# Gated cross-attention in one fused kernel: the second score half narrowed from 296 to 294 columns, and its keys placed by two copies a batch

## The chip, the cores and the metric

The kernel runs on one core of one Trainium2 chip. The metric is the device time of one execution in microseconds (us), lower is better. Three timed executions of the kernel before took 401.82, 402.68 and 400.99 us; their median is 401.82 us.

## The reference

For 16 batches of 512 query rows (width 512) and 77 keys each (width 512), in float32:

```python
qp = q @ Wq + bq;  kp = k @ Wk + bk;  vp = v @ Wv + bv      # k and v are both ctx
w  = softmax(einsum('bqd,bkd->bqk', qp, kp) / sqrt(512))
x  = einsum('bqk,bkd->bqd', w, vp)
gate = concatenate((qp, x), -1) @ Wg + bg
out = x * mask[..., None] * sigmoid(gate) + q
```

The mask is all ones, and no key is masked out.

## The kernel before

**Operands.** Every float32 factor of a large product is kept as a high part (rounded to the fp32r type) and a low part (the rest), and each product is three matmuls: high by high, high by low, low by high (PRODUCTS, L45). The query projection is folded away: a prologue computes, per batch, a matrix `mt` of width 78 (77 keys and one pad column, SK) that gives the scores straight from x, and a matrix `wqg` of width 512 that gives x's share of the gate straight from x.

**The main product.** For a batch, both lie side by side in one tile `ws[b % 2]`, with the free dimensions (high/low, chunk c of 4, half h of 2, 296 columns). HN = 296 is HK + 1 + 256: 39 key columns (HK), one unused column, and 256 columns of `wqg`. So half 0 holds keys 0 to 38 and half 1 keys 39 to 76 and the pad column. A step n (64 of them, NT) is one tile of 128 query rows. `main(n, chunks)` (L413) issues, for each chunk, each of the three products and each half, one matmul of 296 columns (L430): 24 a step, 1536 in all. Half 0 goes to one PSUM bank and half 1 to the next; even steps use banks 4 and 5, odd steps banks 0 and 1.

**The step loop.** TensorE's order (L480 to L490) is: main chunks 0 and 1 of step n; `attend(n - 2)`, four matmuls of 512 columns (L457, L458, L463, L464); main chunk 2; the transpose of the probabilities of step n - 1 (L443); main chunk 3. VectorE reads the scores out of the two banks (L755: columns 0 to 38 of each, times the scale, plus a bias row, into `sc`, 78 wide), takes the minimum over the first 77 (L758), adds the gate's parts (L779) and does the final product and sum (L787, L801). ScalarE copies the 256 gate columns of each half out of PSUM (L576, columns 40 to 295), makes the exponentials from the first 77 columns of `sc` (L585, L587), and the tanh (L608). It also splits the next batch's x^T chunks into high parts (L616), whose low parts GpSimd makes (L833, called from `xT_lo_of`).

**Placing the keys.** `mt` for all batches is made in the prologue. `place_mt(b)` (L840) copies batch b's 78 columns for both parts and four chunks into `ws[b % 2]` on GpSimd, one instruction of 624 elements a partition (L844). It first waits until the last step that read this buffer is done, and its increment of `mt_placed` is what `main` waits for at chunk 0 (L418). GpSimd's loop in the main phase (L883 to L886) is: four low parts of x^T for batch b, then `place_mt(b + 1)`. `ws[0]` and `ws[1]` have columns 0 to 39 of both halves zeroed once, ahead of the first placement (L853, L878).

**The prologue** makes g = Wk Wq^T (L375), `wqg`, `mt` (matmuls of 390 and 468 columns, whose moving operand is read in runs of 78 columns out of every 80), the values and their gate product, in a fixed order of jobs (L350, called from several places). Every order here is written out by hand; there is no planner.

Of the kernel before, what the change touches and what calls it, by code (L numbers as in the profile page):

```python
# [12 lines left out]
B, L, D = 16, 512, 512  # L13
S = 77
SK = S + 1
# [4 lines left out]
SCALE = float(D) ** -0.5  # L20
# [3 lines left out]
KT = KEYS // P  # L24

HK = SK // 2
HN = HK + 1 + D // 2
MKEYS = B * SK
MBATCH = [0, 5, 10, 16]
# [56 lines left out]
def build(nc, io):  # L86
    with ExitStack() as es:
# [8 lines left out]
        psum = es.enter_context(nc.psum_tensor("psum", [P, 8, 512], F32))  # L96
        bank = [psum[:, i, :] for i in range(8)]

        main_ps, vgate_ps, attn_ps, turn_ps = [psum[:, 4:6], psum[:, 0:2]], bank[2:4], bank[6], bank[7]

        u_dram = nc.dram_tensor("u_dram", [2, D], F32, kind="Internal").ap()
        sb_dram = nc.dram_tensor("sb_dram", [SK, B], F32, kind="Internal").ap()
# [5 lines left out]
        mt = sb("mt", A0, [P, 2, C, MKEYS], F32R)  # L108
# [3 lines left out]
        ws = [sb("ws0", C0, [P, 2, C, 2, HN], F32R), sb("ws1", A0 + 2 * C * MKEYS, [P, 2, C, 2, HN], F32R)]  # L112
# [7 lines left out]
        sc = sb("sc", D0 + 8960, [P, 2, SK])  # L120
        wv = sb("wv", E0, [P, 2, C, D], F32R)
        xT = [sb("xT0", F0, [P, 2, C, L], F32R), sb("xT1", E0, [P, 2, C, L], F32R)]
# [10 lines left out]
        x_raw = sb("x_raw", G0, [P, C, L])  # L133
        sb_row = sb("sb_row", G0 + 2048, [P, 2, HK, B])

# [48 lines left out]
        ws_cleared, ws_copied, mt_placed = sem("ws_cleared"), sem("ws_copied"), sem("mt_placed")  # L184
# [161 lines left out]
        def _(pe):  # L346
# [18 lines left out]
            for c in range(C):  # L365

                for n, (s, m) in enumerate(PRODUCTS):
# [6 lines left out]
                    for cc in range(C):  # L374
                        last = pe.matmul(bank[bank_of(J["g", cc])][:, :], wkT[:, s, c, cc * P:(cc + 1) * P], wqT[:, m, c, :],  # L375
                                         start=(c == 0 and n == 0), stop=(c == C - 1 and n == 2))
                        if c == C - 1 and n == 2:
                            last.then_inc(job_done, 1)
            for k in range(C):
                ps = ps_of(("wqg", k))  # L380
                for c in range(C):
                    if k == 0:
                        pe.wait_ge(wg1_lo, c + 1)
                    last = products(ps[:, :], lambda s, c: wqT[:, s, c, k * P:(k + 1) * P], lambda s, c: wg1[:, s, c, :], (c,))
# [7 lines left out]
            for m in range(MB * C):  # L392
                k = m % C
                if m == MB * C - 1:
                    value(0)
                ps = ps_of(("mt", m))
                if m == 0:
                    pe.wait_ge(job_drained, J["g", C - 1] + 1)
                for c in range(C):
                    if m == 0:  # L400
                        pe.wait_ge(ctxT_lo, c + 1)
                    last = products(ps[:, 0:mwide(m)].rearrange("p (b k) -> p b k", k=SK), lambda s, c: g_s[:, s, c, k * P:(k + 1) * P],
                                    lambda s, c: ctxT[:, s, c, mkeys(m)].rearrange("p (b k) -> p b k", k=SP)[:, :, 0:SK], (c,))
# [9 lines left out]
            def main(n, chunks):  # L413

                b, q = n // T, slice(n % T * P, (n % T + 1) * P)
                ps = main_ps[n % 2]
                if chunks[0] == 0:
                    pe.wait_ge(mt_placed, b + 1)  # L418
                    if n == 0:
                        pe.wait_ge(job_drained, max(last_in_bank(4), last_in_bank(5)))  # L420
                    elif n == 1:
                        pe.wait_ge(job_drained, max(last_in_bank(0), last_in_bank(1)))
                    else:
                        pe.wait_ge(gx_made, n - 1)
                for c in chunks:
                    if n % T == 0:
                        pe.wait_ge(xT_lo, b * C + c + 1)
                    for s, m in PRODUCTS:
                        for h in range(2):
                            last = pe.matmul(ps[:, h, 0:HN], xT[b % 2][:, s, c, q], ws[b % 2][:, m, c, h, :],  # L430
                                             start=(c == 0 and (s, m) == PRODUCTS[0]), stop=(c == C - 1 and (s, m) == PRODUCTS[2]))
                if chunks[-1] == C - 1:
                    last.then_inc(main_done, 1)
# [32 lines left out]
            for k in range(1, KT + 1):  # L466
# [5 lines left out]
                ps = ps_of(("vg", k - 1))  # L472
                pe.wait_ge(job_drained, J["vT", k - 1] + 1)
                for c in range(C):
                    if k == 1:
                        pe.wait_ge(wg2_lo[c % 2], c // 2 + 1)
                    last = products(ps[:, :], lambda s, c: vT[(k - 1) % 2][:, s, c, :], lambda s, c: wg2[:, s, c, :], (c,))
# [15 lines left out]
        def _(act):  # L493
# [27 lines left out]
            for c in range(C):  # L521
                job_hi_of(("wqg", c), ws[0][:, HI, c, :, HK + 1:HN], bank[bank_of(J["wqg", c])].rearrange("p (h n) -> p h n", h=2))
            act.wait_ge(dots_made, DOT["wqbk", C - 1] + 1)
# [47 lines left out]
            def x_part(n):  # L571
                act.wait_ge(main_done, n + 1)
                act.wait_ge(sc_made, n + 1)
                if n >= 3:
                    act.wait_ge(tanh_made, n - 2)
                act.activation(gx[:, n % 3, :].rearrange("p (h n) -> p h n", h=2), main_ps[n % 2][:, :, HK + 1:HN], ACT.Copy).then_inc(gx_made, 1)  # L576

# [59 lines left out]
        def _(dve):  # L637
# [43 lines left out]
            for c in range(C):  # L681
                job_lo_of(("wqg", c), ws[0][:, LO, c, :, HK + 1:HN], bank[bank_of(J["wqg", c])].rearrange("p (h n) -> p h n", h=2),
                          ws[0][:, HI, c, :, HK + 1:HN])
            dve.wait_ge(brow_in, 32)
# [5 lines left out]
            for m in range(MB * C):  # L690
                k = m % C
# [6 lines left out]
                if m in (2, 3, 4, 5):  # L698
                    c = m - 2
# [3 lines left out]
                if m in (6, 7, 8, 9):  # L703
                    c = m - 6
# [42 lines left out]
            def softmax_max(n):  # L747

                b, i, t = n // T, n % 2, slice(n % T, n % T + 1)
                dve.wait_ge(main_done, n + 1)  # L750
                if n == 0:
                    dve.wait_ge(sb_in, 16)
                elif n >= 2:
                    dve.wait_ge(exp_made, 2 * (n - 1))
                dve.scalar_tensor_tensor(sc[:, i, :].rearrange("p (h k) -> p h k", h=2), main_ps[i][:, :, 0:HK], -SCALE,  # L755
                                         sb_row[:, :, :, b], ALU.mult, ALU.add).then_inc(sc_made, 1)
                dve.wait_ge(sc_made, n + 1)
                dve.tensor_reduce(negmax[:, t], sc[:, i, 0:S], AX.X, ALU.min).then_inc(negmax_made, 1)  # L758
# [71 lines left out]
        @block.gpsimd  # L830
        def _(pool):
            def lo(dst, src, hi_, made):
                pool.tensor_tensor(dst, src, f32(hi_), ALU.subtract).then_inc(made, 1)  # L833

            def xT_lo_of(b, chunks=range(C)):
                for c in chunks:
                    pool.wait_ge(xT_hi, b * C + c + 1)
                    lo(xT[b % 2][:, LO, c], x_raw[:, c], xT[b % 2][:, HI, c], xT_lo)

            def place_mt(b):  # L840

                if b >= 2:
                    pool.wait_ge(main_done, (b - 1) * T)
                pool.tensor_copy(ws[b % 2][:, :, :, :, 0:HK].rearrange("p s c h k -> p (s c) h k"),  # L844
                                 mt[:, :, :, b * SK:(b + 1) * SK].rearrange("p s c (h k) -> p (s c) h k", h=2)).then_inc(mt_placed, 1)

            pool.memset(ident[:, :], 0.0).then_inc(ident_zeroed, 1)
            pool.wait_ge(ident_zeroed, 1)
            pool.affine_select(out=ident[:, :], in_=ident[:, :], compare_op=ALU.not_equal, fill=1.0, base=0,
                               pattern=[[-1, P]], channel_multiplier=1).then_inc(ident_made, 1)  # L850
            pool.wait_ge(ident_made, 1)
            pool.wait_ge(qk_lo, 2 * C)
            pool.memset(f32(ws[0][:, :, :, :, 0:HK + 1]), 0.0).then_inc(ws_cleared, 1)  # L853
            for c in range(C):
                pool.wait_ge(wv_hi, c + 1)
                lo(wv[:, LO, c], wv_raw[:, c], wv[:, HI, c], wv_lo)
            def v_lo_of(k):
                pool.wait_ge(v_hi, k + 1)
                lo(v_st[k % 2][:, LO, 0:D], v_f[:, :], v_st[k % 2][:, HI, 0:D], v_lo)

            v_lo_of(0)
            for c in range(1, C, 2):
                pool.wait_ge(wg2_hi, c + 1)
                lo(wg2[:, LO, c], wg2_raw[:, c], wg2[:, HI, c], wg2_lo[1])
            for k in range(KT + 1):
                if 1 <= k < KT:
                    v_lo_of(k)
                if k == 3:
                    pool.wait_ge(job_drained, J["mt", MB * C - 1] + 1)
                    pool.wait_ge(ws_cleared, 1)  # L870
                    place_mt(0)
                if k in (7, 8):
                    xT_lo_of(0, range((k - 7) * C // 2, (k - 6) * C // 2))
                if k >= 1:
                    pool.wait_ge(vg_hi, k)
                    lo(v_st[(k - 1) % 2][:, LO, D:2 * D], vg_f[:, :], v_st[(k - 1) % 2][:, HI, D:2 * D], vg_lo)
            pool.wait_ge(job_done, NJ)
            pool.memset(f32(ws[1][:, :, :, :, 0:HK + 1]), 0.0).then_inc(ws_cleared, 1)  # L878
            pool.tensor_copy(ws[1][:, LO, :, :, HK + 1:HN], ws[0][:, LO, :, :, HK + 1:HN]).then_inc(ws_copied, 1)
            pool.wait_ge(ws_cleared, 2)  # L880
            pool.wait_ge(ws_copied, 2)
            place_mt(1)
            for b in range(1, B):  # L883
                xT_lo_of(b)
                if b + 1 < B:
                    place_mt(b + 1)  # L886
# [34 lines left out]
```

## Time and profile before

| | us |
|---|---|
| median of three timed executions | 401.82 (400.99 to 402.68) |
| the profiled execution's own time | 401.24 |
| its span, first to last instruction | 399.4 |
| TensorE matmuls busy in it | 391.9 |
| VectorE / ScalarE / GpSimd busy in it | 269.0 / 229.2 / 134.5 |

In the rows further down, PE is TensorE's matmuls, PEld its weight loads, DVE VectorE, ACT ScalarE, POOL GpSimd and SP the DMA queue. `L430` is line 430 of the kernel. Matmuls overlap in the pipe, so a matmul's own duration (about 300 ns at 296 columns) is longer than the distance from one to the next; the chain of waits gives that distance, as the time of a run of matmuls divided by their number. Releasers are inferred from semaphore events.

### The profile page before, as it was taken

What the parts mean: (1) busy time and instruction counts of PE and PEld (TensorE: products, weight loads), DVE (VectorE), ACT (ScalarE), POOL (GpSimd) and SP (SyncE); (2) the same over time, 40 slices, a digit from 0 to 9 for tenths busy, and PEclk for the clock granted to TensorE, in tenths of its full rate; (3) what the DMA queues carried; (4) which work ended last, traced back from release to release, by engine and by line L of the source; (5) the groups of instructions that cost most, each with busy time, mean ns of one, the idle gap of its engine ahead of it and who ended that gap; (6) DMA issues with size and microseconds to landing.
All of it is one profiled execution on the core that took longest, in us unless ns stands there. A gap on an engine that the chain in (4) does not pass through costs nothing.

```text
span 399.4 us, 7364 instructions
## 1 busy us (share of the span) xinstructions
PE 391.9 (98%) x2386; PEld 360.4 (90%) x2386; DVE 269.0 (67%) x648; ACT 229.2 (57%) x586; POOL 134.5 (34%) x115
## 2 busy tenths in 40 slices
PE   8999999999999999999999999999999999999993
PEld 5889987888899999999999999999999999999992
DVE  4787548664447767776776776776777677677676
ACT  4744233233337676676666666667666666666653
POOL 0004116544848333324333332432423333242100
PEclk9999999999999999999999999999999999999998
DMA  7995634457989988887979888797888879788122
GB/s 248 383 417 204 159 82 160 167 198 282 268 277 301 350 281 225 269 197 276 260 185 268 227 271 223 239 261 210 249 216 274 214 242 268 201 264 256 62 80 79
DMA packets 43440, 92.78 MB, mean 232 GB/s; under 512 B 5099, under 2 KB 5099, under 8 KB 42763
## 3 DMA queue, kind: packets, MB, share of 16 engines
q1 hardware_dynamic: 42539, 90.75, 74.8%
q10 hardware_dynamic: 864, 1.57, 1.1%
q8 instruction: 19, 0.31, 0.3%
q14 instruction: 18, 0.15, 0.1%
HBM read 65.03 MB, written 27.27 MB: 231 GB/s over the span
## 4 chain that ended last, share of the span: by engine, by line
PE 94%; ACT 1%; DVE 1%; DMA 1%; POOL 1%; issue 0%; DVEq 0%; ACTq 0%
PE psum L430 52%; PE psum L350 22%; PE psum L458 4%; PE psum L464 4%; PE psum L457 4%; PE psum L463 4%; PE psum L375 3%; PE psum L443 2%; PE psum L410 1%; DMA wkT_raw<-in_wkT 1%; POOL wg L833 1%; ACT tanh_sb L608 0%; DVE gx L779 0%; DVE prod_sb L787 0%; ACT wg L495 0%
## 5 line engine op out<-in xcount | busy, mean ns | idle before, releaser
L430 PE MATMUL psum<-ws,xT 128*128 128x296 f32 x1536 | 227.9, 303 | 0.0
L430 PEld LDWEIGHTS psum<-ws,xT 128*128 128x128 f32 x1536 | 219.1, 189 | 5.5
L833 POOL TENSOR_TENSOR xT<-x_raw,xT 128x512 fp32r<-128x512 f32 x64 | 82.6, 1294 | 148.1 <-ACT xT L616 148.1
L779 DVE SCALAR_TENSOR_TENSOR gx<-psum,rinv,gx 128x512 f32<-128x512 f32 x64 | 48.1, 752 | 50.4 <-PE psum L458 50.3
L608 ACT ACTIVATE tanh_sb<-gx 128x512 f32<-128x512 f32 x64 | 40.5, 633 | 53.2 <-DVE gx L779 53.2
L787 DVE SCALAR_TENSOR_TENSOR prod_sb<-tanh_sb,psum 128x512 f32<-128x512 f32 x64 | 44.0, 687 | 24.8 <-ACT tanh_sb L608 24.8
L576 ACT ACTIVATE gx<-psum 128x512 f32<-128x512 f32 x64 | 38.3, 599 | 37.8 <-DVE sc L755 37.8
L801 DVE SCALAR_TENSOR_TENSOR out_sb<-prod_sb,out_factor,x_rows 128x512 f32<-128x512 f32 x64 | 48.8, 763 | 0.3 <-issue 0.3
L616 ACT ACTIVATE xT<-x_raw 128x512 fp32r<-128x512 f32 x60 | 37.2, 621 | 1.4 <-DMA x_raw<-in_xT 1.4
L350 PE MATMUL psum<-wv,ctxT 128*128 128x512 f32 x120 | 30.0, 399 | 0.0
L350 PE MATMUL psum<-wg,vT 128*128 128x512 f32 x120 | 29.6, 393 | 0.1
L350 PE MATMUL psum<-ctxT,g_s 128*128 128x390 f32 (+1 forms) x144 | 27.9, 354 | 0.0
L350 PEld LDWEIGHTS psum<-ctxT,g_s 128*128 128x128 f32 x144 | 26.3, 188 | 1.3
L350 PEld LDWEIGHTS psum<-wg,vT 128*128 128x128 f32 x120 | 22.2, 188 | 5.7 <-POOL wg L833 0.9
L457 PE MATMUL psum<-v_ext,wT 128*128 128x512 f32 x64 | 25.3, 396 | 1.1 <-ACT wT L598 0.9
L463 PE MATMUL psum<-v_ext,wT 128*128 128x512 f32 x64 | 25.4, 397 | 0.5 <-DVE prod_sb L787 0.5
L350 PEld LDWEIGHTS psum<-wv,ctxT 128*128 128x128 f32 x120 | 21.9, 188 | 4.3
L464 PE MATMUL psum<-v_ext,wT 125*128 125x512 f32 x64 | 25.6, 399 | 0.0
L458 PE MATMUL psum<-v_ext,wT 125*128 125x512 f32 x64 | 25.2, 394 | 0.0
L833 POOL TENSOR_TENSOR v_st<-v_f,v_st 128x512 fp32r<-128x512 f32 x10 | 13.0, 1303 | 31.4 <-ACT v_st L495 31.4
L585 ACT ACTIVATE prob<-sc,negmax 128x77 f32<-128x77 f32 x64 | 22.5, 352 | 0.8 <-DVE negmax L758 0.8
L598 ACT ACTIVATE wT<-wT 32x128 fp32r<-32x128 f32 x64 | 19.7, 307 | 2.0
(78 smaller groups left out, 422.9 us busy)
## 6 DMA issues: line engine op xcount, KB each, us to landing
x_rows<-in_x SPq DMA_DIRECT2D x32, 512.0 KB, 6.3
out_y<-out_sb SPq DMA_DIRECT2D x64, 256.0 KB, 3.0
x_raw<-in_xT SPq DMA_DIRECT2D x62, 256.0 KB, 5.5
v_dram<-v_st SPq DMA_DIRECT2D x20, 512.0 KB, 3.8
v_ext<-v_dram SPq DMA_DIRECT2D x32, 320.0 KB, 5.8
v_ext<-v_dram SPq DMA_DIRECT2D x16, 192.0 KB, 6.8
ctxT_raw<-in_ctxT SPq DMA_DIRECT2D x4, 640.0 KB, 10.4
ctx_rows<-in_ctx SPq DMA_DIRECT2D x4, 640.0 KB, 5.9
```

Source lines behind the costliest of these rows:

```text
L350: last = pe.matmul(ps, lhs(s, c), rhs(m, c), start=(c == 0 and n == 0), stop=(c == C - 1 and n == 2))
L430: last = pe.matmul(ps[:, h, 0:HN], xT[b % 2][:, s, c, q], ws[b % 2][:, m, c, h, :], start=(c == 0 and (s, m) == PRODUCTS[0]), stop=(c == C ...
L457: pe.matmul(ps[:, :], wT[:, 0, q], v[:, 0, D:2 * D], start=True, stop=False)
L458: pe.matmul(ps[:, :], wT[0:K_B, 1, q], v[0:K_B, 1, D:2 * D], start=False, stop=True).then_inc(vgate_done, 1)
L463: pe.matmul(attn_ps[:, :], wT[:, 0, q], v[:, 0, 0:D], start=True, stop=False)
L464: pe.matmul(attn_ps[:, :], wT[0:K_B, 1, q], v[0:K_B, 1, 0:D], start=False, stop=True).then_inc(attn_done, 1)
L576: act.activation(gx[:, n % 3, :].rearrange("p (h n) -> p h n", h=2), main_ps[n % 2][:, :, HK + 1:HN], ACT.Copy).then_inc(gx_made, 1)
L608: act.activation(tanh_sb[:, n % 2, :], gx[:, n % 3, :], ACT.Tanh, scale=0.5).then_inc(tanh_made, 1)
L779: dve.scalar_tensor_tensor(gx[:, n % 3, :], vgate_ps[n % 2][:, :], rinv[:, n % T:n % T + 1], gx[:, n % 3, :], ALU.mult, ALU.add).then_inc( ...
L787: dve.scalar_tensor_tensor(prod_sb[:, n % 2, :], tanh_sb[:, n % 2, :], 1.0, attn_ps[:, :], ALU.add, ALU.mult).then_inc(prod_made, 1)
L801: dve.scalar_tensor_tensor(out_sb[:, t, :], prod_sb[:, n % 2, :], out_factor[:, t:t + 1], x_rows[b % 2][:, t, :], ALU.mult, ALU.add).then_ ...
L833: pool.tensor_tensor(dst, src, f32(hi_), ALU.subtract).then_inc(made, 1)
```

## The change

Half 1 of the main operand no longer has the pad column and the unused column. Its 38 keys are placed at columns 2 to 39 of the half, right ahead of the 256 gate columns, and its matmuls read columns 2 to 295 of `ws` and write columns 2 to 295 of the bank: 294 columns. Half 0 is as before. The scores are read out of PSUM through a view whose two runs of 39 start 514 elements apart instead of 512, so the last of the 78 elements is now the first gate column; it goes to `sc[..., 77]`, which neither the minimum nor the exponentials read. The placement is two copies a batch, one for each half (312 and 304 elements a partition), each of which increments `mt_placed`, and `main` waits for twice the count.

```diff
+H1 = S - HK
@@ PSUM views
+        flat = psum[:, :, :].rearrange("p i n -> p (i n)")
+        scores_ps = [flat[:, at:at + 2 * (D + 2)].rearrange("p (h n) -> p h n", h=2)[:, :, 0:HK] for at in (4 * D, 0)]
@@ main(n, chunks)
-                    pe.wait_ge(mt_placed, b + 1)
+                    pe.wait_ge(mt_placed, 2 * (b + 1))
...
-                            last = pe.matmul(ps[:, h, 0:HN], xT[b % 2][:, s, c, q], ws[b % 2][:, m, c, h, :],
+                            last = pe.matmul(ps[:, h, 2 * h:HN], xT[b % 2][:, s, c, q], ws[b % 2][:, m, c, h, 2 * h:HN],
@@ softmax_max(n)
-                dve.scalar_tensor_tensor(sc[:, i, :].rearrange("p (h k) -> p h k", h=2), main_ps[i][:, :, 0:HK], -SCALE,
+                dve.scalar_tensor_tensor(sc[:, i, :].rearrange("p (h k) -> p h k", h=2), scores_ps[i], -SCALE,
@@ place_mt(b)
-                pool.tensor_copy(ws[b % 2][:, :, :, :, 0:HK].rearrange("p s c h k -> p (s c) h k"),
-                                 mt[:, :, :, b * SK:(b + 1) * SK].rearrange("p s c (h k) -> p (s c) h k", h=2)).then_inc(mt_placed, 1)
+                pool.tensor_copy(ws[b % 2][:, :, :, 0, 0:HK], mt[:, :, :, b * SK:b * SK + HK]).then_inc(mt_placed, 1)
+                pool.tensor_copy(ws[b % 2][:, :, :, 1, 2:2 + H1], mt[:, :, :, b * SK + HK:b * SK + S]).then_inc(mt_placed, 1)
```

## Rows read from the trace of the kernel before

**Rows 1.** The page: busy time of each engine, its share, its instructions.

```profile
PE 391.9 (98%) x2386; PEld 360.4 (90%) x2386; DVE 269.0 (67%) x648; ACT 229.2 (57%) x586; POOL 134.5 (34%) x115
```

**Rows 2.** The page: the chain that ended last, by engine.

```profile
PE 94%; ACT 1%; DVE 1%; DMA 1%; POOL 1%; issue 0%; DVEq 0%; ACTq 0%
```

**Rows 3.** All waits of TensorE: us in total, times, longest.

```profile
PE psum L364 <- DVE zeros L666: 1.2, 1, 1.2
PE psum L457 <- ACT wT L598: 0.9, 1, 0.9
PE psum L463 <- DVE prod_sb L787: 0.5, 1, 0.5
PE psum L457 <- issue: 0.3, 1, 0.3
```

**Rows 4.** Stretch 142 to 372: busy time, PEclk, DMA share, GB/s.

```profile
142.00:372.00 230.00, 230.00 (x1543) 220.75 (x1541) 162.01 (x425) 152.97 (x425) 78.04 (x67) 1.00 0.84 241
```

**Rows 5.** Chain of waits, two steps: start us, us, what.

```profile
250.86 2.47 PE psum L430 x18
253.33 0.23 PE psum L457
253.56 0.23 PE psum L458
253.79 0.23 PE psum L463
254.02 0.24 PE psum L464
254.26 0.82 PE psum L430 x6
255.08 0.11 PE psum L443
255.19 2.47 PE psum L430 x18
...
259.52 2.47 PE psum L430 x18
```

**Rows 6.** Chain of waits, prologue: 24 matmuls of 512 columns.

```profile
70.63 5.50 PE psum L350 x24
```

**Rows 7.** Groups by line, TensorE, stretch 28 to 43 alone.

```profile
L350 PE MATMUL psum<-ctxT,g_s 128*128 128x390 f32 x86 | 15.6, 341 | 0.0
```

**Rows 8.** Groups by line: out<-in, shapes, xcount | busy us, mean ns | idle before.

```profile
L430 PE MATMUL psum<-ws,xT 128*128 128x296 f32 x1536 | 227.9, 303 | 0.0
L430 PEld LDWEIGHTS psum<-ws,xT 128*128 128x128 f32 x1536 | 219.1, 189 | 5.5
L844 POOL CAST ws<-mt 128x624 fp32r<-128x624 f32 x16 | 11.3, 707 | 13.1 <-PE psum L430 13.0
L847 POOL MEMSET ident<- 128x128 f32 x1 | 0.2, 205 | 0.3 <-POOLq L912 0.3
L853 POOL MEMSET ws<- 128x640 f32 x1 | 0.6, 632 | 10.2 <-DVE wkT L640 10.2
L755 DVE SCALAR_TENSOR_TENSOR sc<-psum,sb_row 128x78 f32<-128x78 f32 x64 | 17.4, 273 | 0.2
```

**Rows 9.** Timeline, a batch's placement: start us, us, what [idle before].

```profile
251.75 0.71 POOL L844 CAST ws<-mt 128x624 fp32r<-128x624 f32 x1 [0.93 <-PE psum L430]
...
252.60 0.75 DVE L801 SCALAR_TENSOR_TENSOR out_sb<-prod_sb,out_factor,x_rows 128x512 f32<-128x512 f32 x1 [0.31 <-issue]
...
253.83 0.75 DVE L779 SCALAR_TENSOR_TENSOR gx<-psum,rinv,gx 128x512 f32<-128x512 f32 x1 [0.48 <-PE psum L458]
...
253.87 1.30 POOL L833 TENSOR_TENSOR xT<-x_raw,xT 128x512 fp32r<-128x512 f32 x1 [1.41 <-ACT xT L616]
```

**Rows 10.** Waits of GpSimd, stretch 130 to 360.

```profile
POOL xT L833 <- ACT xT L616: 138.3, 53, 3.0
```

**Rows 11.** Timeline of GpSimd: the first two placements and what follows.

```profile
76.20 0.70 POOL L844 CAST ws<-mt 128x624 fp32r<-128x624 f32 x1
77.70 1.29 POOL L833 TENSOR_TENSOR v_st<-vg_f,v_st 128x512 fp32r<-128x512 f32 x1 [0.79 <-ACT v_st L495]
...
123.04 0.71 POOL L844 CAST ws<-mt 128x624 fp32r<-128x624 f32 x1
123.71 3.80 POOL L833 TENSOR_TENSOR xT<-x_raw,xT 128x512 fp32r<-128x512 f32 x3
128.22 1.29 POOL L833 TENSOR_TENSOR xT<-x_raw,xT 128x512 fp32r<-128x512 f32 x1 [0.71 <-ACT xT L616]
130.42 0.71 POOL L844 CAST ws<-mt 128x624 fp32r<-128x624 f32 x1 [0.91 <-PE psum L430]
```

## The prediction

> **What bounds the kernel now.** I read the busy shares first: TensorE's matmuls are busy 391.9 us of a 399.4 us span, and the next engine, VectorE, 269.0 [rows 1]. A busy share alone doesn't prove a bound, since matmuls overlap, so the chain that ended last comes next: 94% of it is TensorE [rows 2]. The list of its waits closes the question: four in the whole execution, 2.9 us together [rows 3], one at the very start and the rest single ones. In the stretch from 142 to 372 us TensorE is busy 230.00 us of 230, at a granted clock of 1.00, its 2.4 GHz level [rows 4]. The order of time shows the pattern [rows 5]: a step begins its run of 18 main matmuls at 250.86, at 255.19 and at 259.52, a period of 4.33 us, and inside it nothing but TensorE's own work stands. So a nanosecond taken from or added to a main matmul counts in full, and an edit on another engine counts only if it makes TensorE wait.
>
> **Part 1: 768 matmuls of 294 columns in place of 296.** A step has 24 main matmuls, 12 of them half 1; 64 steps make 768. What is a column worth? The run of 18 takes 2.47 us, 137.2 ns each at 296 columns [rows 5]. The prologue's 24 matmuls of 512 columns take 5.50 us, 229.2 ns each [rows 6]. The difference is 92.0 ns over 216 columns, 0.426 ns a column. At 2.4 GHz one column a cycle would be 0.417 ns, and a fixed part of 137.2 - 123.3 = 13.9 ns remains. Two columns are therefore 0.83 to 0.85 ns, and 768 x 0.85 = 0.65 us saved, about 10 ns of each 4.33 us step. The instructions stay the same in number, 1536 matmuls and 1536 weight loads [rows 8]; the fixed part and the load stay too.
>
> Is the column really what is paid at this width, and not the weight load? A load takes 189 ns by itself [rows 8], longer than the 137.2 ns from one matmul to the next, so loads overlap too, and a pace set by them would give nothing for fewer columns. Against it stands a third width: 86 matmuls of 390 columns begin in a stretch of 15 us [rows 7], 174 ns each; the straight line between 296 and 512 columns gives 177. The three widths lie on one line with about a column a cycle, which a pace set by a fixed load wouldn't give. It could still be that 296 sits just at the knee; the low end of the gain is then 0.
> The Trainium skill, "TensorE: Matmul & The Clock Gate", section "Back-to-back issue gap", says that in a stream of load and matmul pairs the spacing is set by both together, and gives about 81 ns at 128 columns and 131 ns at 512. By its two figures a column is worth 50 / 384 = 0.13 ns, and the estimate for this part would be 768 x 2 x 0.13 = 0.20 us. This case's 229.2 ns at 512 columns [rows 6] is far from its 131, so I go by the rows.
>
> What no row shows is a moving operand, or a PSUM destination, that starts 8 bytes into a half: each half of `ws` now starts on a multiple of 32 bytes (296 x 4 = 1184 bytes a half), and each bank is written from column 0. The nearest rows are the three patterns: over columns / 2.4 GHz the fixed part is 13.9 ns at 296 columns (one run), 229.2 - 213.3 = 15.9 at 512 (one run) and 174.4 - 162.5 = 11.9 at 390 (five runs of 78) [rows 5 to 7]. Broken runs whose length isn't a multiple of four columns cost nothing to be seen, which speaks for no charge here. The spread of 4.0 ns is my bound from both sides for what an address pattern may do to one matmul: 768 x 4.0 = 3.1 us either way. I take 0, as in the row of the broken runs.
>
> **Part 2: two copies a batch.** One copy of 624 elements takes 707 ns, 16 times [rows 8]. Of GpSimd's fixed cost per instruction the two fills speak: 205 ns for 128 elements, 632 for 640 [rows 8], so 0.83 ns an element and 205 - 107 = 98 ns fixed. The two copies have 312 + 304 = 616 elements: (707 - 98) x 616 / 624 + 2 x 98 = 797 ns, 90 ns more a batch, 1.4 us in all. The ends: 9 ns less (no fixed part), 707 ns more (each copy as long as the old one). I take 90 ns.
> Who waits behind it? On GpSimd's queue stand the low parts of x^T of the next batch. In a typical batch the copy ends at 252.46 and the next low part starts at 253.87, having waited 1.41 us for ScalarE [rows 9]; in the main phase such waits come to 138.3 us, 53 times [rows 10]. So 0.09 us, and even 0.71, ends inside that wait. In the prologue the first copy ends at 76.90 with 0.79 us of idle time behind it; the second, at 123.04, is followed at once by three low parts, but the fourth low part again waits 0.71 us for ScalarE [rows 11], and is done at 129.51, before step 3 is: the third copy waits for that step's end and begins at 130.42. Nothing late reaches TensorE. The copy for batch b + 1 is itself due a whole batch later, 4 x 4.33 = 17.3 us. Were the cover gone, 16 x 0.09 = 1.4 us would be the price.
> Beside VectorE: the Trainium skill, "SBUF — State Buffer", section "Who interferes with whom", says that a VectorE instruction with two SBUF inputs contends with a GpSimd instruction that reads SBUF. The output sum (L801) is one; it starts at 252.60, 0.14 us after the copy's end [rows 9], and a copy 90 ns longer still ends ahead of it. At 0.71 us longer it could hold L801 up by about 0.6 us once a batch, ahead of a wait of VectorE of 0.48 us [rows 9].
>
> **Part 3: the score read and the waits.** L755 reads 78 elements in two runs as before, 273 ns [rows 8]; only the distance of the runs changes: 0. The second increment of `mt_placed` comes 0.4 us after the first, a batch ahead of need: 0. The first main steps and the last 10 us behind the last main matmul keep their order.
>
> **Sum.** -0.65 + 0 + 0 = -0.65 us on the profiled execution: 401.24 us becomes 400.6 (span 399.4 to 398.75, 1.84 us around it unchanged). The median of the runs shown lies 0.58 us above the profiled one, so the same saving puts the time at 401.82 - 0.65 = 401.2 us. That is 0.16%, while 0.5% (2.0 us) is about the least that a measurement of this kernel tells from no change.
>
> **Rivals.**
> A, nothing is gained: the load sets the pace, or columns are fetched in fours (an offset of two columns in a half of 296 still touches all 74 groups of four). For it: the load's 189 ns, and that no row has a half so placed. Against it: the line through three widths. Time 401.8.
> B, slower: a moving operand or PSUM write that starts off the old boundary costs more than it saves. Place: each half 1 matmul on TensorE. Price: up to 4.0 ns each, 3.1 - 0.65 = +2.4 us, 404.2 us. It decides from 0.85 ns a matmul on, and is measurable from 0.85 + 2000 / 768 = 3.5 ns on. For it: TensorE has no slack at all [rows 4]. Against it: the broken runs of 390 columns have the smallest fixed part.
> C, clearly faster: the shorter half also lowers the fixed part, as between the 296 and 390 patterns (2.0 ns or more): 768 x 2.0 + 0.65 = 2.2 us, 399.6 us. Nothing but the spread of the rows speaks for it.
> D, GpSimd's two copies come late and hold up a batch's first step. Price with full 0.71 us and no cover: 15 x 0.71 = 10.6 us; the waits of 1.41 us [rows 9] speak against it, and I give it 2% with B's side.
>
> **Chances.** The forecast 58%, A 27%, B and D together 10%, C 5%. The forecast and A both fall within 0.5%, 0.85 together; of that 0.01 goes to faster for the scatter of the runs (400.99 to 402.68). So: faster 0.06, same 0.84, slower 0.10. Range: the forecast and A with the scatter of the runs around them, from 399.8 (C's side begins, and the lowest run less the saving is 400.3) to 403.2 (the highest run, and half of B).
>
> **What would show it.** Right: in the chain the step's period is 4.32 us, the run of 18 main matmuls takes 2.46 us, the period is equal from step to step, TensorE has the same four waits; half 1 rows say 294 columns, and 32 copies on GpSimd take about 400 ns each. A: period 4.33. B: a period above 4.34 with TensorE's waits unchanged; 4.0 ns each would give 4.37. D: a wait of L430 for GpSimd at a batch's first step. The prediction is wrong if the time leaves the range, and its sum is wrong if the period doesn't fall by about 10 ns.

## The result: 2.5 us faster, four times what the columns are worth

The changed kernel takes 399.49 us (median of six executions, 398.55 to 400.09) against 402.04 us before (six, 400.99 to 403.14). The ratio is 0.9936, 95% interval 0.9921 to 0.9952: 2.55 us or 0.64% less. The prediction was 401.2 us, range 399.8 to 403.2, with 0.84 on no change that can be measured. Both the range and the chances missed.

The profiled execution took 400.09 us, its span 398.3. The page's busy line and chain shares look as before [rows 1, 2]:

```profile
PE 389.5 (98%) x2386; PEld 357.6 (90%) x2386; DVE 269.8 (68%) x648; ACT 228.8 (57%) x586; POOL 136.8 (34%) x131
PE 95%; ACT 1%; DMA 1%; DVE 1%; issue 1%; DVEq 0%; ACTq 0%
```

TensorE is still the whole chain; its busy time fell by 2.4 us. The main matmuls, groups by line with shapes kept apart (busy us, mean ns of one), answer to the 1536 rows of one form before [rows 8]:

```profile
L434 PE MATMUL psum<-ws,xT 128*128 128x296 f32 x768 | 216.7, 305 | 0.0
L434 PE MATMUL psum<-ws,xT 128*128 128x294 f32 x768 | 210.8, 297 | 0.0
```

The chain of waits gives the step (start us, us, what), as in [rows 5]:

```profile
251.24 2.43 PE psum L434 x18
253.67 0.23 PE psum L461
253.90 0.23 PE psum L462
254.13 0.23 PE psum L467
254.36 0.24 PE psum L468
254.60 0.82 PE psum L434 x6
255.42 0.11 PE psum L447
255.52 2.43 PE psum L434 x18
```

A run of 18 main matmuls takes 2.43 us where it took 2.47, and the step 4.287 us where it took 4.333: 46.7 ns less, repeated from step to step within a nanosecond or two. (Periods with three decimals are distances between matmul starts in the trace.) Two columns less in twelve matmuls should give 24 x 0.417 = 10.0 ns. The other 36.7 ns, 3.1 ns on each matmul of half 1, have no counterpart in columns.

The sum over the execution closes. Before, the first and last runs of 18 behind a transpose begin at 120.86 and 385.19; after, at 121.83 and 384.12. The interval shrank by 2.04 us over 61 steps. 61 x 46.7 ns is 2.85 us, and 0.81 us was given back at one place that this profile of after has and that of before had not: ScalarE's split of a chunk of x^T (start us, us, engine, line, [idle before]).

```profile
135.51 0.63 ACT L620 ACTIVATE xT<-x_raw 128x512 fp32r<-128x512 f32 x1 [2.54 <-PE psum L434]
136.05 0.62 ACT L612 ACTIVATE tanh_sb<-gx 128x512 f32<-128x512 f32 x1
136.57 0.26 ACT L600 ACTIVATE wT<-psum 128x128 fp32r<-128x128 f32 x1
136.86 0.31 ACT L602 ACTIVATE wT<-wT 32x128 fp32r<-32x128 f32 x1
137.68 0.47 PE L461 MATMUL psum<-v_ext,wT 128*128 128x512 f32 x1 [0.56 <-ACT wT L602]
```

L620 stands 2.54 us; the TensorE work named there had long been done, so it was most likely the chunk's transfer. It holds up tanh and the high probabilities queued behind it on ScalarE, and TensorE then waits at L461. A longer step at this place is in the profiles of kernels with one copy a batch too (4.63 to 5.92 us), so it isn't the change's; of the seventeen profiles of this case only that of before lacks it. The profiled execution of after also began its main work 0.98 us later than before's, because the first weights' transfer took 4.78 us (3.81 before). With 64 steps the loop's gain is 3.0 us; the measured 2.55 us, interval 1.9 to 3.2, agrees.

GpSimd's placement, groups by line, answers to the row of 707 ns [rows 8]:

```profile
L849 POOL CAST ws<-mt 128x304 fp32r<-128x304 f32 x16 | 7.2, 451 | 0.0
L848 POOL CAST ws<-mt 128x312 fp32r<-128x312 f32 x16 | 7.2, 449 | 12.1 <-PE psum L434 12.0
```

Two copies take 900 ns, 193 more than one, where 90 were expected. Their cover held: in the stretch 130 to 360 GpSimd still waits for ScalarE's high parts 136.1 us, near the 138.3 of [rows 10].

### The profile page after: what moved, and what is told of

It reads as the page before. It is cut to its first block, busy times and chain, and to the rows that moved or that the text cites. A ratio compares the mean times of both kernels' runs of the same rounds, so it can differ in the third digit from the quotient of the medians.

```text
span 398.3 us, 7380 instructions
## 1 busy us (share of the span) xinstructions
PE 389.5 (98%) x2386; PEld 357.6 (90%) x2386; DVE 269.8 (68%) x648; ACT 228.8 (57%) x586; POOL 136.8 (34%) x131
## 4 chain that ended last, share of the span: by engine, by line
PE 95%; ACT 1%; DMA 1%; DVE 1%; issue 1%; DVEq 0%; ACTq 0%
PE psum L434 51%; PE psum L354 24%; PE psum L461 4%; PE psum L468 4%; PE psum L462 4%; PE psum L467 4%; PE psum L379 3%; PE psum L447 2%; DMA wkT_raw<-in_wkT 1%; PE psum L414 1%; ACT tanh_sb L612 1%; DVE gx L783 0%; DVE prod_sb L791 0%; DVE out_sb L805 0%; ACT wqT L499 0%
## 5 line engine op out<-in xcount | busy, mean ns | idle before, releaser
L434 PE MATMUL psum<-ws,xT 128*128 128x296 f32 (+1 forms) x1536 | 225.1, 301 | 0.0
L434 PEld LDWEIGHTS psum<-ws,xT 128*128 128x128 f32 x1536 | 216.7, 189 | 5.5
L805 DVE SCALAR_TENSOR_TENSOR out_sb<-prod_sb,out_factor,x_rows 128x512 f32<-128x512 f32 x64 | 50.3, 786 | 0.4 <-issue 0.3
L620 ACT ACTIVATE xT<-x_raw 128x512 fp32r<-128x512 f32 x60 | 37.1, 619 | 2.5 <-PE psum L434 2.5
L461 PE MATMUL psum<-v_ext,wT 128*128 128x512 f32 x64 | 25.4, 396 | 1.7 <-ACT wT L602 1.5
```

Source lines behind the costliest of these rows:

```text
L434: last = pe.matmul(ps[:, h, 2 * h:HN], xT[b % 2][:, s, c, q], ws[b % 2][:, m, c, h, 2 * h:HN], start=(c == 0 and (s, m) == PRODUCTS[0]), s ...
L461: pe.matmul(ps[:, :], wT[:, 0, q], v[:, 0, D:2 * D], start=True, stop=False)
L805: dve.scalar_tensor_tensor(out_sb[:, t, :], prod_sb[:, n % 2, :], out_factor[:, t:t + 1], x_rows[b % 2][:, t, :], ALU.mult, ALU.add).then_ ...
```

## The experiments

The question is where 36.7 ns a step come from: from 294 being a cheap width (W), from the operand's new start (O), from the two copies (C), or from drift. Every experiment leaves the number of matmuls and weight loads as it was. Drift falls at once: timed again beside the experiments, the kernel before had medians of 401.83 to 402.03 us (7 to 19 executions each; one taken by itself was 403.36).

### Forms of half 1, one per batch

Because the period is the same in every step of a kernel, one execution can hold many forms. `VARIANT[b]` gives, for each half, where the operand's read starts, where PSUM's write starts, and the width.

```diff
-                            last = pe.matmul(ps[:, h, 0:HN], xT[b % 2][:, s, c, q], ws[b % 2][:, m, c, h, :],
+                            mo, po, w = VARIANT[b][h]
+                            at = (m * C * 2 + c * 2 + h) * HN + mo
+                            if at + w > 2 * C * 2 * HN:
+                                at, w = at - mo, HN
+                            last = pe.matmul(ps[:, h, po:po + w], xT[b % 2][:, s, c, q],
+                                             ws[b % 2].rearrange("p s c h k -> p (s c h k)")[:, at:at + w],
```

> One kernel on the old layout with one copy a batch, in which the form of half 1's matmuls changes from batch to batch, so that the step period in the chain (4.333 us before, 4.287 us with the change) can be read for each form under the same conditions; gate columns that a form does not cover are left out of the computation or stand shifted. Batches 0, 1 and 11: 296 columns, as before (control). Batches 2 to 6: 294, 292, 290, 288, 280 columns from column 0. Batch 7: 294 columns from column 2, also in PSUM (the change). Batch 8: 294, operand from column 2, PSUM from 0. Batch 9: 294, operand from 0, PSUM from 2. Batch 10: 296 columns, both from column 2. Batches 12 and 13: 298 and 304 columns. Batch 14: both halves 294; batch 15: half 0 alone 294. Theory W (width alone, not in proportion: 296 is a dear width): batches 2, 7, 8 and 9 all at 4.287, batch 10 at 4.333. Theory O (the start 8 bytes on is what helps): batch 2 at 4.323 (0.85 ns times 12), batch 7 at 4.287, batch 10 at about 4.297, and 8 against 9 says whether it is the read or the write. Theory C (the two copies or something outside TensorE): no batch reaches 4.287; 294 columns give 4.323 in every placement.

The two lines with `if` concern the last half of the tile: where a form would read past its end (batches 10, 12 and 13), one matmul of the twelve keeps 296 columns from the half's start. Periods in ns, each the mean of the three that hold one form alone (the width's own share is 5.0 ns a column for the twelve matmuls):

| batch | half 1 | period | columns alone would give |
|---|---|---|---|
| 11 | 296, as before | 4328 | 4333 |
| 2 | 294 from 0 | 4340 | 4323 |
| 3 | 292 from 0 | 4294 | 4313 |
| 4 | 290 from 0 | 4298 | 4303 |
| 5 | 288 from 0 | 4287 | 4293 |
| 6 | 280 from 0 | 4229 | 4253 |
| 7 | 294 from 2, PSUM from 2 | 4318, then 4287, 4287 | 4323 |
| 8 | 294 from 2, PSUM from 0 | 4287 | 4323 |
| 9 | 294 from 0, PSUM from 2 | 4340 | 4323 |
| 10 | 296 from 2, PSUM from 2 | 4334 | 4333 |
| 12 | 298 from 0 | 4358 | 4343 |
| 13 | 304 from 0 | 4347 | 4373 |
| 14 | both halves 294 from 0 | 4320 | 4313 |
| 15 | half 0 alone 294 | 4324 | 4323 |

Batches 8 and 9 settle two things at once: at one width the start of the operand in SBUF moves the period by 53 ns, and the start in PSUM doesn't move it. W falls, since 294 from 0 is dearer than 296. The chain at the change from batch 8 to batch 9 shows it:

```profile
259.72 2.43 PE psum L450 x18
264.00 2.43 PE psum L450 x18
268.29 2.45 PE psum L450 x18
272.61 2.47 PE psum L450 x18
276.95 2.47 PE psum L450 x18
```

Widths read from column 0 wander around the line of a column a cycle, from 26 ns below it to 17 above: 304 columns are cheaper than 298. Batches 7, 10 and 14 aren't settled in their first steps, so the pattern also depends on what ran before; a form that fills only four steps gives its period to some 20 ns, and it stands in one of the two buffers of `ws` and x^T only. So whole kernels had to decide.

### Both halves narrower

> The same with both halves narrowed together from column 0: batches 2 to 10 with 292, 288, 280, 272, 264, 256, 240, 224, 192 columns, 1 and 11 as before; the gate columns beyond are left out. Batches 12 to 14: half 1 with 292 columns, starting 4 columns on in both, in the operand alone, in PSUM alone; batch 15: half 0 alone with 292. A column a cycle (the prediction's line) gives 24 x 0.417 = 10.0 ns of the period for each column: 4.293 at 292, 4.253 at 288, 4.093 at 272, 3.933 at 256. Theory W: the period falls in steps, more than in proportion from 296 to 292. If the weight load sets the pace below some width, the period stops falling there. Theory O: batch 12 below batches 13 to 15.

The edit is the same, with other forms. Both halves from column 0, in ns: 292 columns 4266, 288 4267, 280 4156, 272 4073, 264 3993, 256 3884, 240 3740, 224 3728, 192 3726. From 296 to 240 the period falls by 593 ns for 56 columns of 24 matmuls, 0.44 ns a column: the line of the prediction, with steps in it (292 and 288 are equal). Below 240 it stops. The chain at 192 columns:

```profile
279.91 1.99 PE psum L450 x18
281.90 0.28 PE psum L478
282.18 0.24 PE psum L479
282.42 0.23 PE psum L484
282.65 0.24 PE psum L485
282.89 0.65 PE psum L450 x6
283.54 0.11 PE psum L464
```

1.99 us for 18 are 111 ns each, where 192 columns would stream in 80 ns; at 224 columns, which would take 93 ns, a run of 18 took 2.01 us, 112 ns each. So something that doesn't shrink with the width sets the pace there and is 25 ns away at 296 columns. The weight load that goes with each matmul is the likely candidate; no run changed the load alone. Rival A's knee exists, but not where the kernel works. With 292 columns in half 1, starting 4 on in the operand alone gave 4280, in PSUM alone 4294, in both 4281; from 0 it was 4294. Half 0 alone with 292 gave 4300. Again the operand's start counts and PSUM's doesn't.

### Width alone, in the whole kernel

```diff
-                            last = pe.matmul(ps[:, h, 0:HN], xT[b % 2][:, s, c, q], ws[b % 2][:, m, c, h, :],
+                            last = pe.matmul(ps[:, h, 0:HN - 2 * h], xT[b % 2][:, s, c, q], ws[b % 2][:, m, c, h, 0:HN - 2 * h],
```

> The kernel before with half 1's matmuls cut to columns 0 to 293 in all batches; the last two gate columns of each row are left out, one copy a batch as before. Theory W: the period is 4.287 and the time that of the changed kernel, 399.5 us (2.5 us less than before). Theory O: period 4.323, 0.65 us less than before, 401.4. Theory C: likewise 0.65 us less.

Measured: period 4.340 in every step from batch 2 on; 402.64 us, ratio to before 1.0009 (0.9998 to 1.0020). Two columns less and no gain, if anything a loss of 0.4 us, which is 60 x 6.7 ns. None of the three theories had that value; O is the one whose core stands, without its 0.65 us for the width.

### The same width, the operand read two columns on

```diff
-                            last = pe.matmul(ps[:, h, 0:HN], xT[b % 2][:, s, c, q], ws[b % 2][:, m, c, h, :],
+                            last = pe.matmul(ps[:, h, 0:HN - 2 * h], xT[b % 2][:, s, c, q], ws[b % 2][:, m, c, h, 2 * h:HN],
```

> The same as the run with 294 columns from column 0 (402.64 us, period 4.340), but half 1's operand is read from column 2 to 295; PSUM is still written from column 0, and one copy a batch as before. The output is not the reference's: half 1's scores and gate columns stand two places to the left, and its first two keys are left out. If the start of the operand in SBUF alone makes the difference, the period is 4.287 and the time 399.5 us, that of the changed kernel; if PSUM's start or the two copies have a share, the period is higher than 4.287.

Measured: period 4.287, 399.54 us, ratio 0.9941 (0.9919 to 0.9963), the changed kernel's result with one copy and PSUM written from column 0. The groups by line of both kernels, first the one that reads from column 0, then the one that reads from column 2:

```profile
L430 PE MATMUL psum<-ws,xT 128*128 128x296 f32 x768 | 219.4, 308 | 0.0
L430 PE MATMUL psum<-ws,xT 128*128 128x294 f32 x768 | 213.8, 298 | 0.0
```

```profile
L430 PE MATMUL psum<-ws,xT 128*128 128x296 f32 x768 | 216.7, 305 | 0.0
L430 PE MATMUL psum<-ws,xT 128*128 128x294 f32 x768 | 210.8, 297 | 0.0
```

And two runs of 18 of each in the chain, in the same order, 4.34 and 4.28 us apart:

```profile
252.13 2.47 PE psum L430 x18
256.47 2.47 PE psum L430 x18
```

```profile
250.46 2.43 PE psum L430 x18
254.74 2.43 PE psum L430 x18
```

The second pair of groups is to the last digit that of the changed kernel. The gain isn't confined to half 1: the distance from the start of a half 0 matmul to the next start fell by 3.1 ns on average, that from a half 1 matmul by 1.0 ns. Since matmuls stand in a queue behind each other, this doesn't tell which of the reads was held up. In both kernels each of the 24 distances of a step repeats from step to step within 1 ns over 40 steps, although the work of the other engines differs between the steps of a batch; that speaks against their traffic as the cause.

### The two copies alone

```diff
-                    pe.wait_ge(mt_placed, b + 1)
+                    pe.wait_ge(mt_placed, 2 * (b + 1))
...
-                pool.tensor_copy(ws[b % 2][:, :, :, :, 0:HK]...
+                for h in range(2):
+                    pool.tensor_copy(ws[b % 2][:, :, :, h, 0:HK], mt[:, :, :, b * SK + h * HK:b * SK + (h + 1) * HK]).then_inc(mt_placed, 1)
```

> The kernel before with the placement split into two copies a batch and nothing else: half 1 stays at 296 columns, with its 39 columns from column 0. Theories W and O: period 4.333, no difference in time (0 us, at most +0.1). Theory C: it brings the part of the 2.55 us that the width does not, 1.9 us less than before.

Measured: period 4.333; 401.81 us, ratio 0.9994 (0.9984 to 1.0003). The copies cost and bring nothing; C falls.

### Other starts and other distances of the halves

> One kernel on the old layout again, the form of the main matmuls changing by batch, to see which starts of the operand in SBUF are cheap at one width; PSUM is written from column 0 throughout, and columns are shifted or left out accordingly. Batches 2 to 10: half 1 with 294 columns starting 0, 2, 4, 6, 8, 10, 12, 14, 16 columns on (known: 0 gives a period of 4.340 us, 2 gives 4.287). Batches 1 and 11: as before. 12: half 0 with 294 from column 2. 13: both halves 294 from column 2. 14: both halves 292 from column 4. 15: half 1 with 296 from column 8. In the tile, half 0 starts on a multiple of 64 bytes and half 1 32 bytes past one; the change moves half 1 to 40 bytes past. Theory E (it is the end of the read that matters: an end on a 64 byte boundary, as with 0 to 295 and 2 to 295, is cheap): of the nine, 2 alone and its repeat 16 columns (64 bytes) on, that is none other here, stand near 4.29, all others near 4.34. Theory S (the start within 64 bytes matters): a smooth or repeating pattern with start, 16 on equal to 0. Theory G (a gap between the end of half 0's read and the start of half 1's is what helps, wherever it is): all starts but 0 are at 4.287.

Half 1 with 294 columns starting 0, 2, 4, 6, 8, 10, 12, 14 and 16 columns on: 4340, 4304 (its third step at 4290), 4311, 4297, 4315, 4303, 4346, 4302, 4329 ns. (From 4 on, one matmul of the twelve, which would have read past the tile's end, starts 2 on.) E and G don't fit: 2 isn't alone in being cheap (against E), 12 is as dear as 0 (against G). On S at 64 bytes, by which 16 would equal 0, the 11 ns between them don't decide. Half 1 with all 296 columns from column 8 gave 4339. Half 0 with 294 from column 2 gave 4308, both halves 294 from 2 4313, both 292 from 4 even 4240, which is 53 ns under what its 96 columns less explain; that last width can't hold the 295 and 294 columns that the halves need.

Five kernels changed the room for a half (`WP`, 296 before) and with it the starts in `ws`. All tiles behind `ws[0]`, x^T (the weights) and `v_ext1` among them, moved on as well, by 256 to 1536 bytes, so these kernels don't tell the operand's place from that of the weights:

```diff
+WP = 304
-D0 = C0 + 2 * 2 * C * HN
+D0 = C0 + 2 * 2 * C * WP
-        ws = [sb("ws0", C0, [P, 2, C, 2, HN], F32R), ... HN], F32R)]
+        ws = [sb("ws0", C0, [P, 2, C, 2, WP], F32R), ... WP], F32R)]
```

> The kernel before, each half of the operand in a place of 304 columns instead of 296, so that both halves start on a multiple of 64 bytes and no read of half 0 ends where half 1 begins; 296 columns each, the whole result. Theories E and S (place within 64 bytes): the period moves off 4.333 by 20 ns or more either way. Theory G: it falls by the 3.1 ns a half 1 matmul that the change gained beyond its columns, to about 4.296.

> The changed kernel with places of 304 columns: half 1 starts 8 bytes past a multiple of 64 and ends 32 past one. Theory G: period 4.287 as in the changed kernel. Theory E: the end is no longer on a boundary, 4.32 to 4.34. Theory S: some other value.

> The changed kernel with places of 320 columns: half 1 starts 8 bytes past a multiple of 256 and ends 1184 bytes after that multiple, like half 0. Theory G: 4.287. Theory E: like places of 304. If places of 304 and 320 agree and differ from the changed kernel, the place within 64 bytes decides; if they differ, coarser places do.

> The changed kernel with places of 312 columns a half: half 1 starts 40 bytes past a multiple of 64, as in the changed kernel, and pairs of halves are 2496 bytes apart, 2368 before; both leave 0 over 64. If the place within 64 bytes decides, 4.287 as with the change; if it is another value, coarser places count as well.

> The changed kernel with places of 300 columns, so half 1 starts 56 bytes past a multiple of 64 (40 with the change) and half 0 alternately at 0 and 32 past one. A try for a cheaper place: anything below 4.287 would beat both kernels; from the places seen so far (4.287, 4.293, 4.300, 4.353 with the same columns) the guess is 4.29 to 4.35, with nothing known to tell which.

| kernel | room | period, ns | one execution, us |
|---|---|---|---|
| before (296 + 296 columns) | 296 | 4333 | |
| before | 304 | 4303 | 401.97 |
| changed (296 + 294) | 296 | 4287 | |
| changed | 304 | 4353 | 403.0 |
| changed | 320 | 4297 to 4304, mean 4300 | 399.83 |
| changed | 312 | 4293 | 399.95 |
| changed | 300 | 4310 and 4350 in turn | 402.31 |

The same edit in room of 304 columns turns the sign round: from 4303 to 4353, 50 ns a step dearer with two columns less. This is the chain of that kernel; a run of 6 now takes 0.86 us instead of 0.82:

```profile
252.04 2.45 PE psum L435 x18
254.49 0.23 PE psum L462
254.72 0.23 PE psum L463
254.95 0.24 PE psum L468
255.19 0.24 PE psum L469
255.43 0.86 PE psum L435 x6
256.29 0.11 PE psum L448
256.40 2.45 PE psum L435 x18
```

G, E and S each got some of these values and missed others; S at 64 bytes falls here. With places equal over 64 bytes (296 and 312) 4287 and 4293 came out, with 304 and 320, whose half 1 starts also agree over 64, 4353 and 4300: coarser places count too. No room tried beat the change's 296.

### Place alone, timed

> The kernel before with places of 304 columns a half, the same as the single look (period 4.304 us, 4.333 before), now timed: 296 columns in both halves, one copy a batch, whole result. If the place of the operands alone gives time, without a column or an instruction less, it is 64 x 0.029 = 1.9 us faster than before. If the period read from the chain does not carry over to the time, no difference.

Measured: 400.77 us (twelve executions, 399.63 to 401.45) against 401.90, ratio 0.9968 (0.9957 to 0.9979), 1.3 us faster; the period is 4.303 again. That is less than the 1.9 us expected, whose 30 ns a step lies just outside the interval's 0.8 to 1.7 us. Part of the shortfall is in the profiles: this kernel's has the longer step at L620's place (4.83 us, 0.53 more than its period), that of before has not. It is faster all the same, with every column, every instruction and the result unchanged: the place of tiles alone gives time.

### The weights' tile moved

The other SBUF read of TensorE is the weight load, from x^T. Moving its tiles needs a little room, so the tiles behind them, those of the other engines too, moved by 128 bytes as well.

```diff
+XO = 8
-F0 = E0 + 4096
+F0 = E0 + 4096 + 16
-V0 = F0 + 4096
+V0 = F0 + 4096 + 16
-        xT = [sb("xT0", F0, [P, 2, C, L], F32R), sb("xT1", E0, [P, 2, C, L], F32R)]
+        xT = [sb("xT0", F0 + XO, [P, 2, C, L], F32R), sb("xT1", E0 + XO, [P, 2, C, L], F32R)]
```

> The changed kernel with the tile of the other operand, x^T (from which the weights are loaded), moved on by 32 bytes in SBUF; the moving operand stays where it is. Theory R (what counts is how the two reads, the weight load's and the moving operand's, fall relative to each other in SBUF): the period leaves 4.287, by 10 ns or more. Theory M (the moving operand's own place alone): it stays at 4.287.

> The kernel before with x^T moved on by 32 bytes. Theory R: the period leaves 4.333 by 10 ns or more. Theory M: it stays at 4.333.

> The changed kernel with the x^T tiles 64 and 128 bytes on in place of 32 and 96. If the two reads meet in a pattern that repeats every 64 bytes or less, the period is 4.287 again, where the move by an odd multiple of 32 bytes gave 4.325 to 4.347 in one batch and 4.327 in the next; if coarser places count, another value.

By that room, the tile of odd batches moved by 32 bytes (64 in the last kernel) and that of even ones by 96 (128). Changed kernel, by 32 and 96: 4.325 to 4.347, a pattern that repeats every eight steps, mean 4.332; 401.39 us in one execution. Before, by 32 and 96: 4.295 to 4.352, a pattern that repeats every sixteen steps, mean 4.320; 402.01 us. Changed kernel, by 64 and 128: 4.283 to 4.357, over eight steps, mean 4.317; 400.49 us. The tiles that TensorE uses come round every eight steps, so a pattern over sixteen can't follow from the addresses of one step alone. The chain of the last kernel, runs of 18 only:

```profile
250.64 2.47 PE psum L435 x18
254.99 2.45 PE psum L435 x18
259.33 2.45 PE psum L435 x18
263.63 2.46 PE psum L435 x18
267.96 2.43 PE psum L435 x18
```

The five starts are 4.35, 4.34, 4.30 and 4.33 us apart, in one kernel with one form of matmul. Theory R has its 10 ns and more in all three on average; M falls, as far as the neighbours' 128 bytes aren't the cause. Of what the main and attention matmuls read, x^T alone moved in odd batches, and the changed kernel took 4.327 to 4.347 there; in even batches `v_ext` moved too, and its four matmuls kept their 0.23 to 0.24 us each. Moving the neighbours and not x^T was not tried. The 64 bytes did not restore 4.287, so the pattern doesn't repeat over 64 bytes.

**What is shown and what stays open.** Shown: the gain over the two columns' worth comes from where half 1's operand starts in SBUF; it isn't the width, PSUM, or the copies; the period also depends on the width, the steps before, and the place of other tiles, most likely of those that the weights come from. That points to TensorE's two SBUF reads meeting in a fixed sequence, which is not shown. Which resource they would share, and a rule that gives the period from the addresses, stays open: no theory of 64 bytes, end, start or gap foretold the values.

## Why the prediction missed, by its own steps

- **The bound.** Right. TensorE carried the chain before and after, and every nanosecond of a main matmul showed in the time.
- **A column's worth.** Right as a slope: 0.426 ns was expected, 0.44 came out between 296 and 240 columns. Wrong as the whole of part 1: with the read left where it was, these two columns gave nothing (402.64 us).
- **The weight load's knee.** It lies near 240 columns (111 to 112 ns a matmul below), so the column was what is paid, as argued. The Trainium skill, "TensorE: Matmul & The Clock Gate", section "Back-to-back issue gap", says that load and matmul set the spacing together, which the floor of 111 to 112 ns fits; its figure for 512 columns, 131 ns, doesn't fit the 229 ns here.
- **The start 8 bytes into a half.** This is the step that failed, a term put at 0 that measured 36.7 ns x 64 = 2.35 us of gain. The 0 was taken from the row of the broken runs of 390 columns, and that row was misread: the 86 matmuls of [rows 7] are those in flight in the stretch, and only 84 begin in it. Their starts say so (min/median/max duration, first and last start):

```profile
L350 PE MATMUL psum<-ctxT,g_s x86: 337/340/353, 27.7 to 43.0; 128*128 128x390 f32 x86
```

  85 distances in 15.3 us are 180 ns each, 179.3 from the starts with all digits, not 174.4. The fixed part there is 16.8 ns, the largest of the three and not the smallest, and for the broken runs of 468 columns (215.6 ns a matmul) it is 20.6. So no row spoke for "no charge". The bound of 4.0 ns a matmul held the 3.1 ns that came out, but by luck, as it rests on the same misreading; rightly read, the three rows spread by 2.9 ns, with 468 columns by 6.7. And the bound was not used: the range was cut at 399.8, where it would have reached 398.1.
- **Rivals.** C gave 399.6 us, and 399.5 was measured, but by luck: it let the shorter half lower the fixed part, and shortness had nothing to do with it (width alone: 402.64 us); its 2.0 ns and the argument against B came from the misread row as well. Rival B, the same term with the other sign, is what the identical edit does in room of 304 columns.
- **The two copies.** Hidden, as expected, in size wrong: 193 ns more a batch in place of 90. The fills (98 ns fixed) are no measure for the copies: 707 ns for 624 elements and 450 for 312 leave 193 ns fixed for each, if the time is a straight line.
- **Beside VectorE.** The contention named there is in the traces, and the row taken for typical [rows 9] wasn't: in 13 of 14 placements of the main phase the output sum (L801, here L805) begins while the copy still runs. With two copies it meets the second and took 854 to 875 ns in 12 of 14, where about 750 is usual; two copies alone did the same (mean of all 792 ns, with one copy 763). TensorE did not wait for it. One such place in the changed kernel:

```profile
269.64 0.46 POOL L849 CAST ws<-mt 128x304 fp32r<-128x304 f32 x1
269.78 0.87 DVE L805 SCALAR_TENSOR_TENSOR out_sb<-prod_sb,out_factor,x_rows 128x512 f32<-128x512 f32 x1
```

- **Score read and waits.** 0, as expected; TensorE had no wait for GpSimd in the loop.
- **What would show it.** The period test did its work: 4.287 in place of 4.32 said at once that the sum had missed a term.

The Trainium skill, "SBUF — State Buffer", section "Who interferes with whom", gives TensorE two independent read ports, one for the moving operand and one for weights, and says that TensorE never waits on anyone. Where the moving operand starts changed the step here by 53 ns, and with the weights' tile moved the step changed as well. That isn't waiting for another engine, which the page means; but independent ports don't make places free, and here the measurement decides.

## What to carry to other kernels

Where TensorE runs without a gap, the distance between matmuls of one shape is a sum of its columns and a fixed part that shifts by a few nanoseconds with where its operands start in SBUF; over 1536 matmuls that was worth 1 to 3 us in either direction, more than trimming two columns. So when an edit moves an operand, an estimate needs a term of both signs for its place, and a gain found beside such a move should be split by a kernel that changes the place alone. The period of a step in the chain of waits shows it in a single profile, to a nanosecond, where the time needs a dozen executions; and the best place has to be tried, since the same edit gained 47 ns a step in one layout and lost 50 in another.

## What the runs showed of the hardware that was not expected

- At 294 columns, the operand's start in SBUF moved the step of 24 main matmuls between 4.287 and 4.340 us, PSUM's start not at all.
- The sequence is deterministic: in most layouts every step has the same period within 2 ns; in others it repeats every two steps (4.310, 4.350), every eight (4.283 to 4.357) or every sixteen (4.295 to 4.352).
- Fewer columns can cost time: 296 columns 4.333 and 294 from the same start 4.340 in whole kernels; 298 columns 4.358 and 304 4.347 in four steps each.
- Below about 240 columns a pair of fp32r weight load and matmul took 111 to 112 ns whatever the width.
- Matmuls whose moving operand was read in broken runs of 78 columns had fixed parts of 16.8 ns (390 columns) and 20.6 ns (468), against 13.9 and 15.9 in one run (296, 512).
- VectorE's sum of two SBUF operands took about 110 ns longer when it began during the second of two GpSimd copies (854 to 875 ns for about 750).
